# A five-stage image network on one core: the Fourier layer folded twice, row transfers split by channel block, the turn of a pass reordered

## Chip, core and metric

The kernel runs on one NeuronCore of a Trainium2 chip. The metric is the device time of one launch that computes all 64 images, in microseconds; lower is better.

## What is computed

`x` holds 64 images of 96 channels and 28 x 28 points (784 tokens), float32. Each image goes through five stages, one after the other; nothing passes between images.

```
x = L0(x)                       # routed conv block: 1x1 expansion 96 -> 576, 5x5 depthwise conv whose taps and
                                # projection are a softmax-weighted mix of 4 experts, squeeze-excite, projection to 96
x = x + L1(groupnorm(x))        # local 7x7 window attention with top 8, then a small dense layer
t = t + L2_attn(layernorm(t))   # Fourier layer, below
t = t + ffn(layernorm(t))       # dense 96 -> 384 -> 96, values rounded to 8-bit floats
t = t + linear_attention(layernorm(t)); t = t + ffn(layernorm(t))
```

The Fourier layer, with N = 784 tokens and 192 hidden channels:

```
h = relu(bn(x @ w1.T))
X = fft(h, axis=tokens, norm='ortho')
xr = relu(X.real * rd - X.imag * idg + rb)
xi = relu(X.imag * rd + X.real * idg + ib)
y = ifft(xr + 1j * xi, norm='ortho').real
o = bn(y @ w2.T)
```

## The kernel before

The work is a pipeline over images. A pass (one turn of `for nth in range(reps)` in every engine's program) runs stage a, the conv steps of image i; stage b, the excite and projection of L0, L1 and the Fourier layer of image i-1; and stage c, the two dense layers and the linear attention of image i-2. `nxt` says that a next image is prepared: its router and the first expansions. The main body is a Fori loop of five rounds with `reps=12`; eight further calls of `passes` fill and drain the pipeline. Each call of `passes` ends with a barrier of all engines. There are 64 passes with stage b.

Every engine's program is written out by hand in its own order and the engines meet by semaphores, named in `SEMS`: `pe.wait_ge(ready["hA"], ...)` waits for the instruction that increments `hA`. Each engine works strictly through its list, so a wait holds up everything written behind it on that engine.

**Expansion and conv.** 576 hidden channels form four blocks of 128 and a last one of 64. `expand` (L506, L510) makes one half of a block's rows as unit `("E", j)`: units 2n and 2n+1 belong to block n, unit 8 is the last block. ScalarE's `keep("E", j)` (L862) applies SiLU and writes the unit to `h1p` (two blocks at a time) or `h1x`. `move_rows(n)` (L377) then copies row groups from there to `hR` by DMA, in eight transfers issued by SP: `move_rows(0)` moves blocks 0 and 1 in one go for the next pass, `move_rows(2)` blocks 2 and 3, `move_rows(4)` the last. `conv` (L477) runs 90 steps in five steps for each of 18 pairs of channel groups; its weights `wmat` are built by GpSimd (L1434) and its sums leave PSUM by ScalarE (`keep("C", q)`, L853). Units share the two banks of PA in the order of the list `turns`; a unit waits until the one two places before it has been copied out.

Pairs 0 to 3 of the conv read block 0's rows and pairs 4 to 7 block 1's. Steps 0 to 9 stand at the head of a pass, the remainder between the other stages.

**The turn of a pass.** TensorE ends a pass with `contract(1)` (the last product of the second dense layer, `rest(19)`), then begins the next with unit E8, the transposes `turn_tokens` of `xh` (`rest(0)`, which waits for the Fourier layer's output and ScalarE's copy of `y`), conv steps 0 to 9, and `excite(0)` (L522), which needs the sums of all five blocks after ScalarE's `silu_conv` (L877). Then E4, E5, `excite(1)` (L528), E6, E7 and the projection (L539), which needs `wps`, VectorE's product of the mixed projection weights `wpw` and the gate `sg`.

**The Fourier layer.** `fft` is two real matrices. Since cos is even and sin is odd in the token index, tokens t and 784-t are folded first: TensorE makes the 192 hidden channels of 4 x 99 tokens of the first half into PC and of the mirrored half into PB (L767), ScalarE writes relu of the first to `hA`, VectorE forms sum and difference `hE`, `hO` (L1367):

```
for part, folded in enumerate((hE, hO)):
    for j in range(NFT):
        m = pe.matmul(p[0:C, part, 0:NF], folded[:, j, half_c * C:(half_c + 1) * C],
                      cst["dft"][:, j, part * NF:(part + 1) * NF], ...)
```

NF is 393 and NFT 4, so that each of the two channel halves (first PC, then PB) takes eight matmuls of 393 columns (L782). ScalarE (L1064, L1065, L1069) and VectorE (L1379 to L1388) apply the complex mixing and relu on 96 x 393 tiles, `w2` follows (L799, part 1, then part 0), ScalarE copies to `U` (L1079, L1082), and `inverse` (L815) transforms back, again 4 matmuls of 393 columns for each part; between the pieces of its part 0 stand the products of the second dense layer (`xq`, `hq`). ScalarE scales part 1 to `odd`; VectorE combines it with `enh` in two additions (L1397, L1398) and adds part 0 in two more instructions (L1408, L1411), which write `xh`.

A float32 matmul shows as two instructions in the profile.

## Time and profile before

| | |
|---|---|
| median of three runs | 7378.57 us (7372.95 to 7382.24) |
| the profiled execution | 7378.01 us, span 7376.2 us |
| TensorE matmul | busy 6766.0 us, 92% of the span |
| TensorE weight load | 4381.2 us, 59% |
| VectorE | 4458.1 us, 60% |
| ScalarE | 3630.4 us, 49% |
| GpSimd | 2508.4 us, 34% |
| mean granted TensorE clock | 0.979 |
| DMA | 444.96 MB, mean 60 GB/s |

Busy time is the union of an engine's instructions. Instructions of TensorE overlap, so the duration of a merged row reaches a little into the next one; starts are the better measure. A pass begins again every 110 to 112 us inside the loop.

### The profile page before, as it was taken

To read this page: it belongs to the slowest core of one execution; us is meant where nothing else is said; L and a number is where in the kernel's file an instruction comes from. 1 tells how busy PE (TensorE), PEld (TensorE's weight loads), DVE (VectorE), ACT (ScalarE), POOL (GpSimd) and SP (SyncE) were. 2 spreads that over 40 slices of the span, in tenths; PEclk is the share of its full clock that TensorE was granted. 3 is DMA by queue.
4 is the path that set the end of the run, shared out by engine and by line. 5 is a ranking of instruction groups with operands and counts; after the bars stand their busy time and mean duration, and the time that the engine had idled before them with its cause. 6 is when DMAs were issued, how large, how long until landed. Compare 5 with 4: busy or idle time off the path is not lost. (4 is left out here: it accounts for less than half of the span.)

```text
span 7376.2 us, 129015 instructions
## 1 busy us (share of the span) xinstructions
PE 6766.0 (92%) x47744; PEld 4381.2 (59%) x47744; DVE 4458.1 (60%) x13541; ACT 3630.4 (49%) x8589; POOL 2508.4 (34%) x2575
## 2 busy tenths in 40 slices
PE   4899999999999999999999999999999999999996
PEld 3556665665656656566666656666566566566663
DVE  1566666665666656566666656656566566566664
ACT  2444554554455455445545544554554455455443
POOL 3333333333333333333333323333333333333330
PEclk9999999999999999999999999999999999999997
DMA  4233233232232232232332332323322322323320
GB/s 98 50 63 70 47 69 67 50 69 55 59 71 55 59 71 55 59 71 46 69 69 48 69 60 56 70 56 60 69 55 59 70 55 62 70 47 68 70 44 5
DMA packets 767417, 444.96 MB, mean 60 GB/s; under 512 B 375793, under 2 KB 753923, under 8 KB 766556
## 3 DMA queue, kind: packets, MB, share of 16 engines
q1 hardware_dynamic: 766754, 436.36, 29.4%
q8 instruction: 387, 6.34, 0.4%
q14 instruction: 276, 2.26, 0.1%
HBM read 25.01 MB, written 19.27 MB: 6 GB/s over the span
## 5 line engine op out<-in xcount | busy, mean ns | idle before, releaser
L1434 POOL TENSOR_TENSOR wmat<-c_diag,kerg 128x320 f32<-128x320 f32 x2304 | 2161.1, 965 | 3243.7 <-PE PA L477 2157.8
L477 PE MATMUL PA<-hR,wmat 128*64 128x196 f32 x23040 | 2254.0, 341 | 57.0 <-DMA hR<-h1p 34.0
L477 PEld LDWEIGHTS PA<-hR,wmat 128*64 128x64 f32 x23040 | 1586.3, 139 | 683.1 <-issue 344.9
L853 ACT ACTIVATE accR<-PA 128x392 f32<-128x392 f32 x576 | 287.0, 498 | 1109.1 <-PE PA L477 1095.6
L539 PE MATMUL PB<-accC,wps 128*96 128x448 f32 (+3 forms) x1280 | 466.6, 505 | 1.2 <-DVE wps L1135 1.2
L506 PE MATMUL PA<-xcur,c_exp_w 96*128 96x392 f32 x1024 | 419.7, 523 | 15.4 <-ACT h1p L862 1.3
L862 ACT ACTIVATE h1p<-PA,bn 128x392 f32<-128x392 f32 x512 | 343.0, 678 | 140.0 <-PE PA L506 140.0
L815 PE MATMUL PB<-c_idft,sq 99*96 99x393 f32 (+1 forms) x1024 | 382.0, 495 | 0.0
L1309 DVE TENSOR_TENSOR big<-PC,c_mask 112x308 f32<-112x308 f32 (+2 forms) x448 | 201.4, 449 | 291.6 <-PE PC L683 287.7
L782 PE MATMUL PC<-c_dft,big 99*96 99x393 f32 x1024 | 355.1, 499 | 2.0 <-DVE big L1367 2.0
L1129 DVE TENSOR_TENSOR sg<-PB,c_se_b 128x5 f32<-128x5 f32 x64 | 10.5, 165 | 572.8 <-PE PB L528 572.8
L539 PEld LDWEIGHTS PB<-accC,wps 128*96 128x96 f32 (+1 forms) x1280 | 193.1, 162 | 268.6 <-issue 202.3
L877 ACT ACTIVATE accC<-accC,bn 128x784 f32<-128x784 f32 (+1 forms) x320 | 328.8, 1032 | 48.0 <-issue 22.9
L782 PE MATMUL PB<-c_dft,big 99*96 99x393 f32 x1024 | 348.7, 492 | 0.0
L720 PE MATMUL PB<-big,vT 112*96 112x112 f32 (+1 forms) x2432 | 316.1, 267 | 29.1 <-ACT big L1034 29.0
L918 ACT ACTIVATE room<-PD 128x784 f16<-128x784 f32 x320 | 263.0, 822 | 162.0 <-PE PD L444 162.0
L1183 DVE BATCH_NORM_STATS2 st<-PD 98x6 f32<-98x96 f32 x1536 | 271.0, 248 | 85.3 <-PE PD L546 85.3
L1199 DVE TENSOR_SCALAR xt<-PD,r,nm 98x96 f32<-98x96 f32 x1024 | 308.4, 367 | 2.4
L683 PE MATMUL PC<-v 96*112 96x308 f32 (+2 forms) x896 | 293.0, 421 | 5.0 <-ACT v L999 0.6
L1225 DVE TENSOR_SCALAR room<-room,b1q 128x784 f16<-128x784 f16 x384 | 160.5, 418 | 220.6 <-ACT room L918 220.6
L720 PEld LDWEIGHTS PB<-big,vT 112*96 112x96 f32 (+1 forms) x2432 | 259.7, 163 | 52.1 <-ACT big L1034 44.0
L1336 DVE SCALAR_TENSOR_TENSOR big<-big 112x308 f32<-112x308 f32 (+2 forms) x448 | 285.8, 704 | 0.0
(221 smaller groups left out, 11361.0 us busy)
## 6 DMA issues: line engine op xcount, KB each, us to landing
hR<-h1p SPq DMA_DIRECT2D x1024, 212.0 KB, 4.6
accC<-accR SPq DMA_DIRECT2D x512, 196.0 KB, 3.4
hR<-h1x SPq DMA_DIRECT2D x512, 53.0 KB, 4.1
kerg<-kernp SPq DMA_DIRECT2D x512, 50.0 KB, 2.4
xcur<-in_x SPq DMA_DIRECT2D x64, 294.0 KB, 3.6
out_dram<-xw SPq DMA_DIRECT2D x64, 294.0 KB, 2.6
accC<-accR SPq DMA_DIRECT2D x128, 98.0 KB, 2.6
c_dft<-in_dft SPq DMA_DIRECT2D x1, 1215.8 KB
```

Of the source, the lines that this page charges most:

```text
L477: ins = pe.matmul(PA[64 * t:64 * t + 64, bank("C", q), p % 2 * CW:(p % 2 + 1) * CW], wmat[:, p % WSLOTS, t, dx].rearrange("p c r -> p (c r ...
L506: ins = pe.matmul(dst, cst["exp_w"][:, j // 2 * 128:j // 2 * 128 + 128], phase_rows(xcur[:], j % 2), start=True, stop=True)
L539: m = pe.matmul(PB[0:C, r, 0:ACOL[r]], wps[0:kept, n, :], data, start=(n == 0), stop=(n == NB - 1))
L683: pe.matmul(PC[0:TT, t % 2, 0:kn], v[:, t * TT:(t + 1) * TT], v[:, k0:k0 + kn], start=True, stop=True).then_inc(ready["sims"], 1)
L720: m = pe.matmul(PB[0:C, t // 4, (t % 4) * TT:(t % 4 + 1) * TT], vT[0:n, t - 1 + j, :], pT[0:n, t, j, :], start=(j == js[0]), stop=(j == js ...
L782: m = pe.matmul(p[0:C, part, 0:NF], folded[:, j, half_c * C:(half_c + 1) * C], cst["dft"][:, j, part * NF:(part + 1) * NF], start=(j == 0) ...
L815: m = pe.matmul(PB[0:C, part, 0:NF], U[0:fn, part * NFT + j, :], cst["idft"][0:fn, part * NFT + j, :], start=(j == 0), stop=(j == NFT - 1))
L853: A(accR[:, n % ASLOTS, :], src, ACT.Identity).then_inc(ready["kept"], 1)
L862: A(hidden_rows(n), src.rearrange("p (s y x) -> p s y x", s=2, x=W), ACT.Silu, scale=bn1[:, 0, blk:blk + 1], bias=bn1[:, 1, blk:blk + 1]). ...
L877: m = A(y, y, ACT.Silu, scale=bn2[0:rows, 0, n:n + 1], bias=bn2[0:rows, 1, n:n + 1], accum_out=ssum[0:rows, n:n + 1])
L1199: m = dve.tensor_scalar(to[:, t, 0:C], p[0:KT, t // 4, t % 4 * C:(t % 4 + 1) * C], r[:, t:t + 1], nm[:, t:t + 1], ALU.mult, ALU.add)
L1434: m = gp.tensor_tensor(wmat[:, p % WSLOTS, t], cst["diag"][:].unsqueeze(1).unsqueeze(3).to_broadcast([128, K5, GC, ROUT]), taps.unsqueeze( ...
```

## The change

1. *Fourier layer.* The even and odd frequencies are now separate, too. The four token groups (first quarter, second quarter, and the mirrors of each) are laid out so that quarter t and its partner 392-t stand side by side: `xl` has four groups of 2 x 99 tokens. VectorE makes sum and difference as before (into the new tile `pairs`) and of each again sum and difference (into `folds`). Each quarter q is then two matmuls of 197 or 196 columns instead of four of 393. The inverse makes the contributions of even and odd frequencies to 197 tokens apart, again two matmuls of 197 columns each; `unfold` forms their sum and difference, with ScalarE's scaled copy `odd_k`, and the output needs two more additions. The tables `dft` and `idft` have half the size.
2. *Row transfers.* For the next pass's blocks 0 and 1, eight transfers each of half the size (`move_first_rows`), on two semaphores; conv step 0 waits for block 0's alone, step 20 for block 1's. E0, E1, E2, E3 run in this order. ScalarE's copy of E4 waits for block 0's rows, that of E6 for block 1's.
3. *The turn.* E8 now stands at the end of a pass, between the inverse's last piece and `contract(1)`. The next pass begins with conv steps 0 to 9, and `turn_tokens` of `xh` follows them.
4. *VectorE's and ScalarE's lists.* `mix_projections` moves from behind the layer norm to the head of the pass; `route(1)` moves ahead of the fold (VectorE) and ahead of the layer norm's scaling (ScalarE). `U` is written by one copy for each part instead of two.

The diff, cut to its core:

```
-            turns = [("E", 8), ("C", 0)] + [("E", j) for j in (4, 5, 6, 7)] + [("C", q) for q in range(1, 6)] \
-                + [("R", 0)] + [("C", q) for q in range(6, NQUAD)] + [("E", j) for j in (0, 2, 1, 3)]
+            turns = [("C", 0)] + [("E", j) for j in (4, 5, 6, 7)] + [("C", q) for q in range(1, 6)] \
+                + [("R", 0)] + [("C", q) for q in range(6, NQUAD)] + [("E", j) for j in FIRST]
...
+                        def move_first_rows(n):
+                            for s in (2, 3, 6, 7, 0, 1, 4, 5):
+                                if s in (2, 0):
+                                    sp.wait_ge(ready["kept"], at["kept"] + emptied("E", 2 * n + (s == 0)))
+                                sp.dma_start(hR[s::RIN, n:16:2, 0:RUN], group_rows(n, s)[:, n, :]).then_inc(ready[f"rows_moved{n}"], 16)
...
-                                    if nth and p == 0:
-                                        pe.wait_ge(ready["rows_moved0"], at["rows_moved0"])
+                                    if nth and p in (0, 4):
+                                        pe.wait_ge(ready[f"rows_moved{p // 4}"], at[f"rows_moved{p // 4}"])
...
-                        expand((8,))
+                        conv(10)
                         rest(0)
-                        conv(10)
                         excite(0)
...
-                            pe.wait_ge(ready["folded"], at["folded"] + 2)
                             for half_c, p in enumerate((PC, PB)):
-                                for part, folded in enumerate((hE, hO)):
-                                    for j in range(NFT):
-                                        m = pe.matmul(p[0:C, part, 0:NF], folded[:, j, half_c * C:(half_c + 1) * C],
-                                                      cst["dft"][:, j, part * NF:(part + 1) * NF],
-                                                      start=(j == 0), stop=(j == NFT - 1))
+                                for q in range(4):
+                                    part, k0, kn = q // 2, q % 2 * NEV, NEV - q % 2
+                                    if half_c == 0:
+                                        pe.wait_ge(ready["folded"], at["folded"] + q + 2 + q // 2)
+                                    for j in (0, 1):
+                                        m = pe.matmul(p[0:C, part, k0:k0 + kn], folds[:, q, j * FH + half_c * C:j * FH + half_c * C + C],
+                                                      cst["dft"][:, j, part * NF + k0:part * NF + k0 + kn],
+                                                      start=(j == 0), stop=(j == 1))
...
                             for j in js:
-                                fn = min(FT, NF - j * FT)
-                                m = pe.matmul(PB[0:C, part, 0:NF], U[0:fn, part * NFT + j, :], cst["idft"][0:fn, part * NFT + j, :],
-                                              start=(j == 0), stop=(j == NFT - 1))
+                                fn = FTILES[j][1]
+                                m = pe.matmul(PB[0:C, part, j // 2 * NEV:(j // 2 + 1) * NEV], U[0:fn, part * NFT + j, :],
+                                              cst["idft"][0:fn, part * NFT + j, :], start=(j % 2 == 0), stop=(j % 2 == 1))
...
-                        expand((0, 2, 1, 3))
+                        expand((0, 1, 2, 3))
...
                         inverse(0, (2, 3))
+                        expand((8,))
                         rest(19)
...
+                        keep("E", (8,))
+                        if b:
+                            act.wait_ge(ready["inverse"], at["inverse"] + 2)
+                            A(odd_k[0], PB[0:C, 0, NEV:2 * NEV], ACT.Identity, scale=bnf[:, 0, 0:1]).then_inc(ready["odd_k"], 1)
                         silu_conv((0, 1, 2))
...
+                        mix_projections()
                         excite()
...
-                            for folded, op in ((hE, ALU.add), (hO, ALU.subtract)):
-                                dve.scalar_tensor_tensor(folded.rearrange("p (b j) c -> p b (j c)", b=2), PB[0:FT, :, 0:2 * FH], 0.0,
+                            for kind, op in enumerate((ALU.add, ALU.subtract)):
+                                dve.scalar_tensor_tensor(pairs[:, kind], PB[0:FT, :, 0:2 * FH], 0.0,
                                                          hA[:].rearrange("p (b j) c -> p b (j c)", b=2), ALU.max, op)\
                                    .then_inc(ready["folded"], 1)
-                        route(1)
+                                dve.wait_ge(ready["folded"], at["folded"] + 3 * kind + 1)
+                                for q, op in enumerate((ALU.add, ALU.subtract)):
+                                    dve.tensor_tensor(folds[:, 2 * kind + q], pairs[:, kind, 0], pairs[:, kind, 1], op)\
+                                       .then_inc(ready["folded"], 1)
...
+                        def unfold(part):
+                            dve.wait_ge(ready["inverse"], at["inverse"] + 2 - part)
+                            dve.wait_ge(ready["odd_k"], at["odd_k"] + 2 - part)
+                            for low, op in enumerate((ALU.add, ALU.subtract)):
+                                m = dve.scalar_tensor_tensor(unfolded[part][:, low], PB[0:C, part, 0:NEV], bnf[:, 0, 0:1], odd_k[part],
+                                                             ALU.mult, op)
+                            m.then_inc(ready["sides"], 1)
+                            dve.wait_ge(ready["sides"], at["sides"] + 4 - 3 * part)
```

How the lists read at three places. TensorE at the turn of a pass inside the loop, before (L815 inverse, L444 the dense products, L510 E8, L546 the transposes, L477 conv steps at two rows a step, L522 `excite(0)`):

```order
L815 MATMUL PB<-c_idft,sq 96x393
L444 MATMUL PD<-xq,w1q 128x392 x2
L815 MATMUL PB<-c_idft,sq 96x393 x2
L444 MATMUL PD<-room,w2q 96x392 x6
L510 MATMUL PA<-xcur,c_exp_w 64x392 x2
L546 MATMUL PD<-c_ident,xh 98x96 x8
L477 MATMUL PA<-hR,wmat 64x196 x20
L522 MATMUL PB<-ssum,c_se_w 24x1 x5
```

The same place in the changed kernel:

```order
L830 MATMUL PB<-c_idft,sq 96x197
L459 MATMUL PD<-xq,w1q 128x392 x2
L830 MATMUL PB<-c_idft,sq 96x197 x2
L525 MATMUL PA<-xcur,c_exp_w 64x392 x2
L459 MATMUL PD<-room,w2q 96x392 x6
L492 MATMUL PA<-hR,wmat 64x196 x20
L561 MATMUL PD<-c_ident,xh 98x96 x8
L537 MATMUL PB<-ssum,c_se_w 24x1 x5
```

E8 has moved ahead of the last contraction and the conv steps ahead of the transposes. VectorE from the layer norm's last copy to the mixing of the Fourier layer, before:

```order
L1359 COPY xl<-PB 96x392
L1118 TENSOR_SCALAR wpw<-c_pw,rw 128x480
L1121 SCALAR_TENSOR_TENSOR wpw<-c_pw,rw,wpw 128x480 x3
L1238 TENSOR_TENSOR kvm<-PD,c_heads 96x96
L1367 SCALAR_TENSOR_TENSOR big<-PB,rn 99x768 x2
L1151 RECIPROCAL rwr<-rws 128x1
L1153 TENSOR_SCALAR rw<-rwe,rwr 128x4
L1154 TENSOR_SCALAR rw<-rwe,rwr 128x4
L1162 TENSOR_SCALAR kernp<-c_dw,rw 128x5x25
L1165 SCALAR_TENSOR_TENSOR kernp<-c_dw,rw,kernp 128x5x25 x3
L1379 SCALAR_TENSOR_TENSOR big<-PC,c_f_mix,big 96x393
```

And in the changed kernel:

```order
L1380 COPY xl<-PB 96x2x196
L1160 TENSOR_SCALAR rw<-rw 128x4
L1172 RECIPROCAL rwr<-rws 128x1
L1174 TENSOR_SCALAR rw<-rwe,rwr 128x4
L1182 TENSOR_SCALAR kernp<-c_dw,rw 128x5x25
L1185 SCALAR_TENSOR_TENSOR kernp<-c_dw,rw,kernp 128x5x25 x3
L1258 TENSOR_TENSOR kvm<-PD,c_heads 96x96
L1389 SCALAR_TENSOR_TENSOR pairs<-PB,rn 99x768
L1394 TENSOR_TENSOR big<-pairs 99x384 x2
L1389 SCALAR_TENSOR_TENSOR pairs<-PB,rn 99x768
L1394 TENSOR_TENSOR big<-pairs 99x384 x2
L1404 SCALAR_TENSOR_TENSOR big<-PC,c_f_mix,big 96x393
```

The `wpw` mix is gone from here, the router's part stands ahead of the fold, and four additions are new. SP at the end of a pass with its waits, before:

```order
L389 DMA accC<-accR 32x4x392 [waits kept]
L385 DMA accC<-accR 32x4x196 [waits kept]
L385 DMA accC<-accR 32x4x196
L377 DMA hR<-h1p 16x16x212 [waits kept]
L377 DMA hR<-h1p 16x16x212 x3
```

In the changed kernel, where this group of four stands four times, twice for each block:

```order
L402 DMA accC<-accR 32x4x392 [waits kept]
L398 DMA accC<-accR 32x4x196 [waits kept]
L398 DMA accC<-accR 32x4x196
L391 DMA hR<-h1p 16x8x212 [waits kept]
L391 DMA hR<-h1p 16x8x212 x3
```

Each transfer has half the groups, and there are twice as many.

## Rows read from the trace of the kernel before

**Rows 1.** The page's costliest groups: busy, mean ns | idle before, releaser

```profile
L862 ACT ACTIVATE h1p<-PA,bn 128x392 f32<-128x392 f32 x512 | 343.0, 678 | 140.0 <-PE PA L506 140.0
...
L782 PE MATMUL PC<-c_dft,big 99*96 99x393 f32 x1024 | 355.1, 499 | 2.0 <-DVE big L1367 2.0
```

**Rows 2.** Timeline of TensorE, one pass: start, duration, line, tile, [idle before]

```profile
3141.56 1.54 PE L767 MATMUL PC<-wf,xl 97*99 97x192 f32 x8
...
3146.57 5.52 PE L782 MATMUL PC<-c_dft,big 99*96 99x393 f32 x16
...
3160.34 1.63 PE L799 MATMUL PC<-c_f_w,big 96*99 96x96 f32 x16
...
3163.86 2.81 PE L815 MATMUL PB<-c_idft,sq 99*96 99x393 f32 x8
...
3171.65 0.51 PE L444 MATMUL PD<-xq,w1q 96*128 96x392 fp8e5 x2 [0.25 <-ACT xq L932]
...
3176.01 0.53 PE L444 MATMUL PD<-room,w2q 128*96 128x392 fp8e5 x2 [0.40 <-DVE room L1228]
3176.47 0.88 PE L510 MATMUL PA<-xcur,c_exp_w 96*64 96x392 f32 x4
3178.36 0.84 PE L546 MATMUL PD<-c_ident,xh 96*98 96x96 f32 x8 [1.01 <-ACT y L950]
3179.66 5.22 PE L477 MATMUL PA<-hR,wmat 128*64 128x196 f32 x40 [0.46 <-DMA hR<-h1p]
3184.81 0.49 PE L522 MATMUL PB<-ssum,c_se_w 128*24 128x1 f32 x10
```

**Rows 3.** Timeline of TensorE, the same stretch of another pass

```profile
1927.54 1.63 PE L799 MATMUL PC<-c_f_w,big 96*99 96x96 f32 x16
...
1946.82 3.54 PE L477 MATMUL PA<-hR,wmat 128*64 128x196 f32 x40 [0.42 <-DMA hR<-h1p]
1950.29 0.50 PE L522 MATMUL PB<-ssum,c_se_w 128*24 128x1 f32 x10
```

**Rows 4.** Windows: length, busy of PE, PEld, DVE, ACT, POOL, granted clock, DMA

```profile
3180.00:3182.00 2.00, 2.00 (x16) 1.49 (x14) 0.00 (x0) 0.83 (x3) 0.00 (x0) 0.50 0.50 151
```

**Rows 5.** Timeline of VectorE, the pass of rows 2

```profile
3141.66 2.23 DVE L1121 SCALAR_TENSOR_TENSOR wpw<-c_pw,rw,wpw 128x480 f32<-128x480 f32 x3
...
3144.69 1.82 DVE L1367 SCALAR_TENSOR_TENSOR big<-PB,rn 99x768 f32<-99x768 f32 x2 [0.64 <-PE PB L767]
...
3152.13 0.62 DVE L1379 SCALAR_TENSOR_TENSOR big<-PC,c_f_mix,big 96x393 f32<-96x393 f32 x1 [3.62 <-PE PC L782]
...
3157.58 0.62 DVE L1379 SCALAR_TENSOR_TENSOR big<-PB,c_f_mix,big 96x393 f32<-96x393 f32 x1 [2.28 <-PE PB L782]
...
3159.72 1.04 DVE L1388 SCALAR_TENSOR_TENSOR big<-big 96x393 f32<-96x393 f32 x2
...
3168.62 0.57 DVE L1397 TENSOR_TENSOR ln_t<-enh,v 96x393 f32<-96x393 f32 x1 [0.68 <-ACT v L1087]
...
3178.71 0.97 DVE L1235 TENSOR_TENSOR xw<-xw,y 96x784 f32<-96x784 f32 x1
...
3188.06 0.17 DVE L1129 TENSOR_TENSOR sg<-PB,c_se_b 128x5 f32<-128x5 f32 x1 [8.38 <-PE PB L528]
```

**Rows 6.** Timeline of ScalarE, the pass of rows 2

```profile
3165.35 1.28 ACT L928 ACT_TABLE_LOAD   x1
...
3174.34 1.04 ACT L877 ACTIVATE accC<-accC,bn 128x784 f32<-128x784 f32 x1
...
3180.08 0.19 ACT L877 ACTIVATION_READ_ACCUMULATOR accC<-accC,bn 64x1 f32 x1
```

**Rows 7.** Timeline of SP's queue, and DMA issues: KB each, us to landing

```profile
3169.11 5.29 SPq L377 DMA_DIRECT2D hR<-h1p  x8
...
3197.29 5.06 SPq L377 DMA_DIRECT2D hR<-h1x  x8
...
hR<-h1p SPq DMA_DIRECT2D x1024, 212.0 KB, 4.6
```

More of the change, by code:

```diff
@@ L1043, in _ @@
                         keep("C", (6,))
+                        route(1)
                         rest(7)
@@ L1402, in _ @@
                         if b:
-                            dve.wait_ge(ready["inverse"], at["inverse"] + 2)
                             if c:
@@ L1513, in shape_constants @@
     import numpy as np
[L1514 removed]
+    n = np.arange(2 * FT)
+    k = np.concatenate([np.arange(0, NF, 2), np.arange(1, NF, 2)])
     ang = 2 * np.pi * (np.outer(n, k) % T) / T
     scale = 1 / np.sqrt(T)
[L1518 to L1523 removed]
+    ends = np.where((k == 0) | (k == NF - 1), 0.5, 1.0)
+    dft = np.concatenate([np.cos(ang), np.sin(ang)], 1) * scale
+    dft = dft.reshape(2, FT, 2 * NF).transpose(1, 0, 2)
+    idft = np.zeros((FT, 2 * NFT, NEV))
+    ang = ang[:NEV].T
     for part, m in enumerate((-np.cos(ang), -np.sin(ang))):
         m = m * ends[:, None] * scale
[L1526 to L1528 removed]
+        for j, (k0, kn) in enumerate(FTILES):
+            idft[:kn, part * NFT + j] = m[k0:k0 + kn]
     mask = np.full((TT, WIN), NEG)
```

149 lines of the change are left out of this document (71 added, 78 removed).

## The prediction

> **What bounds the kernel now.** The page's busy shares come first: TensorE leads, so I read its timeline over one whole pass (one image; the Fori body holds twelve) and looked for idle time. Of the two families the change halves, the forward transform (L782) shows 5.5 us for the half that goes to PC [rows 1] and the same again for PB, 11 us of a pass of about 111, and the inverse (L815) 2.8 us for four matmuls, so 5.5 us for its eight [rows 2]. Their cost goes by columns: 393 columns take about 0.68 us per matmul (two instructions). From the first expansion on, TensorE waits often: for `xq`, for `hq`, 1.01 us for ScalarE's `y`, 0.46 us for the row transfers, and `excite(0)` (L522) starts 24.47 us after the projection (L799) [rows 2]. In another pass the same stretch takes 22.75 us: the ten conv steps need 3.54 us there and 5.22 us here [rows 2, 3], because the clock granted here stood at half (1.2 GHz) from 3180 to 3182 us [rows 4]. So: dense work through the transform, then a chain of ScalarE, VectorE and SP at the turn of the pass. The gain has to be traced through both.
>
> **Forward transform.** Removed: half the columns of 16 matmuls. Nearest row for 192 columns with 99-column weights is L767, 1.54 us for four matmuls, 0.38 each with the pipeline's tail counted [rows 2]; scaling 5.5/8 by 197/393 gives 0.345. I take 0.35: a half takes 2.8 us instead of 5.4. Added on VectorE: four `tensor_tensor` of 384 columns, each near L1397's 393 (0.57 us, starts some 0.5 apart) [rows 5]; bounds 0.45 and 0.62, I take 0.5. The fold L1367 starts at 3144.69 and takes 0.91 per instruction. New: fold 1 to 3145.6, its two sums at 3146.1 and 3146.6, fold 2 to 3147.5, its sums at 3148.1 and 3148.6. TensorE wants the first at 3146.57 as before [rows 2], runs two quarters to 3148.0, waits 0.2, and ends the first half at 3149.6, the second at 3152.5 (before: VectorE starts on the halves at 3152.13 and 3157.58, 0.2 us after their ends [rows 5]). The mixing stays 393 wide: six VectorE instructions, 3.2 us per half; the sine part is ready 2.66 us after the first of them starts (3157.58 to the end of the first L1388 at 3160.24) [rows 5]. Half 0 now runs 3149.8 to 3153.0, half 1 starts there, its sine part is ready at 3155.6. TensorE's own work between (2.96 us) would let L799 start at 3155.5. So L799 moves from 3160.34 to 3155.7: **4.6 us gained**, where the columns alone gave 5.2. `route(1)` moves ahead of the fold on VectorE (some 2.1 us, between the `xl` copy and `kvm`); it takes the place of the `wpw` mix, about 2.7 us (2.23 for three of its four instructions [rows 5]), so nothing is delayed.
>
> The Trainium skill, VectorE: DVE Perf Modes, section on the TRN2 errata, says that each instruction with SBUF sources pays a fixed extra and asks for tiles of 512 elements or more, which speaks against four more of 384; its fp32 `tensor_tensor` formula, (N+151)/0.96, gives an estimate of 0.557 us. The trace's 0.57 agrees; with no overlap of successive starts the first half would end 0.25 us later, and the sum shrink by 14 us over 55 passes.
>
> **From L799 to `excite(0)`**, in us after L799, before from [rows 2, 6]. The inverse's first part starts at 3.52 and takes 1.4 instead of some 2.65. E0 follows at 4.9 (was 6.2), but ScalarE's table load ends at 6.29 as before [rows 6], so its copy runs 6.3 to 7.0 (0.68 [rows 1]); E2 and E3 wait for the copies of E0 and E1 and end at 8.75 (was 9.56). From there the chain through `xq`, the hidden copies and `hq` is as long as before and starts 0.8 earlier: the last contraction ends at 15.3 (was 16.1), with 0.7, 0.4 and 0.6 us of idle in front of it. So of 2.6 us saved in the inverse 0.8 arrives. E8 (0.88 us [rows 2]) goes into the idle time before that contraction. Its ScalarE copy and the new `odd_k` copy (0.4 to 0.6) stand ahead of `silu_conv`, whose first instruction moves from 14.0 to about 14.95; five of them and the `y` copy end 5.93 later, as before (3174.34 to 3180.27 [rows 6]): 20.9. The ten conv steps start at 15.35 instead of 19.3, and end by 18.9; `turn_tokens` 0.7 more; then TensorE waits 1.2 us for ScalarE. `excite(0)` at **20.9**, against 22.75 in a fast pass and 24.47 in the other [rows 2, 3]: 1.8 or 3.5 gained. If the half clock falls on the conv steps again, 15.35 + 5.2 + 0.8 = 21.4, so only 0.5 of it is felt.
>
> Cover that can go: the `wpw` mix (2.7 us) now stands at the head of VectorE's pass. `y`'s two additions there end near 20.3 (they follow the `y` copy, which shifts with `silu_conv`), the mix ends at 23.0, and `sg` is due at 20.9 + 3.25 = 24.15 (before: 3184.81 to 3188.06 [rows 2, 5]). 1.1 us of margin; without it the delay would pass one to one to the projections. Queued behind it are `wps`, the token statistics and both `layer0_out`.
>
> **Row transfers.** SP needs 5.29 us to issue eight, 0.66 each, and 5.06 us for eight of a quarter of the size (`h1x`); one of the large ones lands 4.6 us after its issue [rows 7]. Now sixteen halves. Block 0's eight: from 7.0 to 12.3, the last issued at 11.65 and landed by 14.3 to 16.3 (half the bytes; the upper end is the whole one's 4.6). The conv can start as late as 16.65 without moving `excite(0)`. Block 1's: issued to 17.6, landed by 21.6; first wanted by ScalarE's copy of E6 at about 24.5. Nothing shown, at this price.
>
> The Trainium skill, DMA: Bandwidth & Descriptors, Rules for kernel authors, asks to coalesce small transfers into large ones, since under 64 KB one pays mostly overhead. A half here is 106 KB and the issue time of the rows above hardly depends on size, so the trace has the split cost eight more issues and little else; that rule is the ground of the rival on transfers below.
>
> **Sum.** A fast pass gains 4.6 + 1.8 = 6.4, one with the half clock 4.6 + 3.5 = 8.1. Both kinds are common, and half clock will cost something afterwards too: I take 7.0. 64 passes carry this work; 5 x 11 = 55 run into a next one inside the loop: 385 us. The other nine end at a barrier, where only the forward part counts, less up to 1 us for a later end: 9 x 4 = 36. The first three passes end on the row transfers and pay 5.3 us each for the longer issue: -15 (two constant tables halve; not credited). Total 406 off the profiled execution's 7378 (span 7376.2 and 1.8 around it; the median is 7378.57): **6970**.
>
> **The rivals.**
> 1. *Half clock in the open* (0.20). The tail keeps short waits, and one more of 1.2 us ahead of `excite(0)`. If each pass loses what the 5.22 against 3.54 shows, 1.7 us [rows 2, 3], where nothing hides it, a pass gains 4.7 to 5.5: 7060 to 7100 at the worst, 7040 in the middle. For it: the half clock already follows the waits at the turn [rows 4]. Against: TensorE now has conv steps there.
> 2. *The tail gives more* (0.12). Slow stretches vanish because conv steps replace waits: 8.1 in nearly all passes, 445 + 36 - 15 = 466: 6910.
> 3. *VectorE on the path* (0.12). Sums at 0.62, 0.1 us per own wait, and the 1.1 us margin of the mix gone: 0.5 + 0.5 us per pass, 55 in all: 7025.
> 4. *Weights bound the narrow matmuls* (0.02). If 197 columns took as long as 393, the forward would only gain VectorE work: about 7370. L767 at 0.38 each speaks against it.
> 5. *Slower, by the transfers* (0.03). Sixteen issues must land before E6's copy at 24.5. At 1.32 us per issue, twice the row, block 1 lands at 7.0 + 21.1 + 4.6 = 32.7: 8.2 us late in each pass against 7.0 gained, 66 us slower: 7445. It decides at 1.25 us per issue; measured is 0.66.
>
> The forecast itself, 6.4 to 7.6 a pass, 6935 to 7005: 0.51. The range takes in rival 2 and most of 1 and 3: 6895 to 7075. A measurement here tells about 0.2%, 15 us, from no change: faster 0.95, same 0.02, slower 0.03.
>
> **What would show it.** L797 (the forward) near 2.9 us per eight matmuls; a wait of about 0.2 us before the third quarter; L814 (L799 before) about 14.1 us after the first L780 (L767 before, 18.8); the third expansion waiting for E0's copy; the last contraction ending 15.3 after it; conv steps straight behind, then about 1 us idle before `excite(0)`, released by ScalarE. Wrong if VectorE's `sg` comes late, if the conv waits for `hR`, or if the granted clock's mean falls below 0.979.

## The result and the profile after

The changed kernel takes 7182.78 us (median of 4 runs, 7177.17 to 7185.40) against 7378.86 us before: ratio 0.9734, 95% interval 0.9717 to 0.9751. It is 196 us faster. The forecast was 6970 us with a range of 6895 to 7075, so it was too hopeful by 213 us.

The profiled execution has a span of 7178.9 us and a mean granted clock of 0.959 (0.979 before). The costliest groups of its page, which answer to [rows 1], with the mixing on VectorE, whose group stands under the page's list (columns as there):

```profile
L554 PE MATMUL PB<-accC,wps 128*96 128x448 f32 (+3 forms) x1280 | 535.1, 564 | 1.2 <-DVE wps L1154 1.2
L521 PE MATMUL PA<-xcur,c_exp_w 96*128 96x392 f32 x1024 | 490.7, 602 | 43.2 <-ACT h1p L879 42.7
...
L1413 DVE SCALAR_TENSOR_TENSOR big<-big 96x393 f32<-96x393 f32 x256 | 249.5, 1013 | 0.0
...
L797 PE MATMUL PC<-c_dft,big 99*96 99x197 f32 (+1 forms) x1024 | 198.3, 336 | 12.3 <-DVE big L1394 12.3
```

The transform L797 costs what was forecast: 198.3 us where L782 had 355.1. But two groups that the change doesn't touch are dearer: the projections L554 (0.564 us each) and the expansions L521 (0.602). And one instruction of L1413, 0.593 before, takes 1.01 us.

TensorE's timeline of one pass after, to be held against [rows 2] and [rows 3]:

```profile
3382.97 1.54 PE L780 MATMUL PC<-wf,xl 97*99 97x192 f32 x8
...
3387.97 1.50 PE L797 MATMUL PC<-c_dft,big 99*96 99x197 f32 x8
3389.63 1.57 PE L797 MATMUL PC<-c_dft,big 99*96 99x197 f32 x8 [0.17 <-DVE big L1394]
...
3391.21 2.83 PE L797 MATMUL PB<-c_dft,big 99*96 99x197 f32 x16
...
3398.40 1.63 PE L814 MATMUL PC<-c_f_w,big 96*99 96x96 f32 x16 [1.57 <-DVE big L1413]
3400.55 0.87 PE L561 MATMUL PD<-c_ident,xw 96*98 96x96 f32 x8 [0.52 <-DVE xw L1261]
...
3414.37 3.54 PE L492 MATMUL PA<-hR,wmat 128*64 128x196 f32 x40
3417.92 0.84 PE L561 MATMUL PD<-c_ident,xh 96*98 96x96 f32 x8
3419.88 0.49 PE L537 MATMUL PB<-ssum,c_se_w 128*24 128x1 f32 x10 [1.12 <-ACT accC L894]
3420.30 1.58 PE L521 MATMUL PA<-xcur,c_exp_w 96*128 96x392 f32 x4
3421.82 2.01 PE L543 MATMUL PB<-z,c_se_w 24*128 24x1 f32 x10
3423.76 2.98 PE L521 MATMUL PA<-xcur,c_exp_w 96*128 96x392 f32 x4
3426.53 8.47 PE L554 MATMUL PB<-accC,wps 128*96 128x448 f32 x20
```

Two things are to be seen. `L814` starts 15.43 us after L780, not 14.1: 1.57 us of that is a wait for VectorE's L1413. And from `excite(0)` (L537) to the end of L554 it is 15.12 us. Before, the same stretch takes 11.81 us, from L522 at 3184.81 [rows 2] to the end of this row:

```profile
3189.37 7.25 PE L539 MATMUL PB<-accC,wps 128*96 128x448 f32 x20
```

The conv steps ahead of it take 3.54 us after, at the full clock. Windows of two us after (columns as in [rows 4]):

```profile
3419.00:3421.00 2.00, 1.12 (x12) 0.88 (x13) 2.00 (x2) 1.46 (x4) 1.75 (x2) 1.00 0.10 30
3421.00:3423.00 2.00, 2.00 (x10) 1.37 (x9) 1.89 (x4) 1.34 (x2) 0.00 (x0) 0.79 0.43 121
3423.00:3425.00 2.00, 2.00 (x6) 1.58 (x7) 1.14 (x4) 0.21 (x1) 0.00 (x0) 0.50 0.00 0
3425.00:3427.00 2.00, 2.00 (x4) 0.91 (x3) 1.93 (x16) 0.90 (x2) 0.00 (x0) 0.50 0.00 0
3427.00:3429.00 2.00, 2.00 (x4) 0.79 (x3) 0.00 (x0) 1.74 (x2) 0.00 (x0) 0.51 0.12 24
```

The granted clock is full through the wait and half (1.2 GHz) from about 3422 to 3429. The records of these traces know only these two levels, so a mean clock c gives the time at half clock, 2(1 - c) x span: 310 us before, 589 us after. Half of it is lost work, 155 and 294 us; as a loss of time this is an estimate, since TensorE also waits in part of it.

Not every pass is like this one. From the start of `excite(0)` to the end of the projection, over the 64 passes of each profiled execution:

| profiled execution | under 12.3 us | 12.3 to 14.5 | over 14.5 | half clock within, us |
|---|---|---|---|---|
| before | 62 | 2 | 0 | 12 |
| after | 8 | 16 | 40 | 337 |
| after, wait filled | 38 | 16 | 10 | 128 |
| after, both edits | 36 | 19 | 9 | 131 |
| turn only | 9 | 2 | 53 | 391 |
| turn only, wait filled | 36 | 4 | 24 | 182 |

(The edits of the last four rows follow below.) All 64 stretches together take 760 us before and 918 after, 158 us more.

VectorE and GpSimd in the same pass (start, duration, line, tile):

```profile
3392.85 0.61 DVE L1408 SCALAR_TENSOR_TENSOR big<-PC,c_f_mix,big 96x393 f32<-96x393 f32 x1
3393.38 2.35 DVE L1413 SCALAR_TENSOR_TENSOR big<-big 96x393 f32<-96x393 f32 x2
...
3397.79 1.76 DVE L1413 SCALAR_TENSOR_TENSOR big<-big 96x393 f32<-96x393 f32 x2
```
```profile
3392.31 4.21 POOL L1467 TENSOR_TENSOR wmat<-c_diag,kerg 128x320 f32<-128x320 f32 x4 [11.83 <-DMA kerg<-kernp]
3396.93 2.19 POOL L1467 TENSOR_TENSOR wmat<-c_diag,kerg 128x320 f32<-128x320 f32 x2 [0.41 <-PE PA L492]
```

GpSimd now mixes the next pass's `wmat` while VectorE mixes the spectrum. L1413's pair takes 2.35 and 1.76 us where L1388's took 1.04 [rows 5]. GpSimd's instructions are longer, too: 1.05 and 1.10 us each in these two rows, where one at 3379.56, ahead of the mixing, took 0.92. L1408, which reads one source from PSUM, keeps its 0.61 beside the same GpSimd work.

### The profile page after: what moved, and what is told of

Its sections match the earlier page's. It is cut to its first block and busy times, and to the rows that moved or that the text cites. A ratio compares the mean times of both kernels' runs of the same rounds, so it can differ in the third digit from the quotient of the medians.

```text
span 7178.9 us, 130046 instructions
## 1 busy us (share of the span) xinstructions
PE 6418.0 (89%) x47744; PEld 4436.0 (62%) x47744; DVE 4859.2 (68%) x14055; ACT 3626.6 (51%) x8525; POOL 2600.9 (36%) x2576
## 5 line engine op out<-in xcount | busy, mean ns | idle before, releaser
L1467 POOL TENSOR_TENSOR wmat<-c_diag,kerg 128x320 f32<-128x320 f32 x2304 | 2251.2, 1004 | 2740.7 <-PE PA L492 1968.3
L492 PE MATMUL PA<-hR,wmat 128*64 128x196 f32 x23040 | 2212.6, 336 | 119.8 <-PEq L1496 51.9
L554 PE MATMUL PB<-accC,wps 128*96 128x448 f32 (+3 forms) x1280 | 535.1, 564 | 1.2 <-DVE wps L1154 1.2
L521 PE MATMUL PA<-xcur,c_exp_w 96*128 96x392 f32 x1024 | 490.7, 602 | 43.2 <-ACT h1p L879 42.7
L554 PEld LDWEIGHTS PB<-accC,wps 128*96 128x96 f32 (+1 forms) x1280 | 224.5, 187 | 332.7 <-issue 282.2
L1195 DVE SCALAR_TENSOR_TENSOR x<-PB,bn,xsh 96x448 f32<-96x448 f32 (+1 forms) x128 | 79.6, 622 | 451.3 <-PE PB L554 451.3
L1478 POOL TENSOR_SCALAR xsh<-xcur,bn 96x784 f32<-96x784 f32 x64 | 58.6, 916 | 890.7 <-DVE x L1195 890.7
L521 PEld LDWEIGHTS PA<-xcur,c_exp_w 96*128 96x128 f32 x1024 | 198.9, 217 | 197.5 <-ACT h1p L879 121.2
L814 PE MATMUL PC<-c_f_w,big 96*99 96x96 f32 (+2 forms) x2048 | 209.6, 257 | 94.0 <-DVE big L1413 94.0
L1484 POOL TENSOR_TENSOR v<-enh,x 96x784 f32<-96x784 f32 x64 | 120.4, 1881 | 454.4 <-DVE enh L1368 454.4
```

The source lines that it names most:

```text
L492: ins = pe.matmul(PA[64 * t:64 * t + 64, bank("C", q), p % 2 * CW:(p % 2 + 1) * CW], wmat[:, p % WSLOTS, t, dx].rearrange("p c r -> p (c r ...
L521: ins = pe.matmul(dst, cst["exp_w"][:, j // 2 * 128:j // 2 * 128 + 128], phase_rows(xcur[:], j % 2), start=True, stop=True)
L554: m = pe.matmul(PB[0:C, r, 0:ACOL[r]], wps[0:kept, n, :], data, start=(n == 0), stop=(n == NB - 1))
L1467: m = gp.tensor_tensor(wmat[:, p % WSLOTS, t], cst["diag"][:].unsqueeze(1).unsqueeze(3).to_broadcast([128, K5, GC, ROUT]), taps.unsqueeze( ...
```

## The experiments

Theory A: the order at the turn brings half clock behind `excite(0)`, and that is on the path. Theory B: `route(1)`, moved ahead, starts GpSimd's `wmat` beside VectorE's mixing and slows it. All times below are medians; "clock" is the mean granted clock of the profiled execution, which need not be the median one; the kernel before was 7376 to 7380 us in each group. "Filled" means that two matmuls whose product is used nowhere stand in a wait of TensorE, "held" that GpSimd may begin with the next `wmat` only when `xw` is written, "the routing's part" is point 4 of the change without the copy of `U`. A line of code has a number of its own in each kernel: L817 and L1416 of the kernel with both edits are L814 and L1413 of the kernel after.

| kernel | us | ratio [95%] | clock |
|---|---|---|---|
| before, second fold only | 7075 | 0.9589 [0.9573, 0.9605] | 0.970 |
| before, turn only | 7468 | 1.0127 [1.0110, 1.0144] | 0.961 |
| before, half transfers only | 7318 | 0.9917 [0.9900, 0.9933] | 0.983 |
| turn only, wait filled | 7352 | 0.9948 [0.9925, 0.9971] | 0.975 |
| fold only, wait filled | 7044 | 0.9547 [0.9531, 0.9563] | 0.980 |
| after, without the routing's part | 7097 | 0.9625 [0.9591, 0.9659] | 0.960 |
| the same, wait filled | 7012 | 0.9509 [0.9493, 0.9525] | 0.973 |
| fold and routing, old turn | 7187 | 0.9756 [0.9735, 0.9778] | 0.967 |
| the same, GpSimd held | 7055 | 0.9558 [0.9541, 0.9574] | 0.970 |
| the same, half transfers, wait filled | 6996 | 0.9478 [0.9463, 0.9494] | 0.977 |
| **after** | 7183 | 0.9734 [0.9717, 0.9751] | 0.959 |
| after, wait filled | 7094 | 0.9626 [0.9606, 0.9646] | 0.972 |
| after, same work behind `excite(0)` | 7189 | 0.9752 [0.9735, 0.9768] | 0.968 |
| after, unit 4 ahead of `excite(0)` | 7113 | 0.9647 [0.9631, 0.9663] | 0.964 |
| after, GpSimd held | 7102 | 0.9626 [0.9610, 0.9642] | 0.964 |
| after, both (held, filled) | **6955** | 0.9420 [0.9405, 0.9436] | 0.974 |
| both, and two more waits filled | 6953 | 0.9422 [0.9406, 0.9437] | 0.976 |
| held, unit 4 ahead | 6987 | 0.9481 [0.9465, 0.9497] | 0.972 |
| held, unit 4 ahead, rest filled | 6959 | 0.9444 [0.9428, 0.9460] | 0.974 |

**The wait ahead of `excite(0)` filled.** In the kernel after:

```diff
                         rest(0)
+                        if c and nxt:
+                            for hf, cols in ((0, HALF), (1, HALF // 2)):
+                                pe.matmul(PC[:, hf, 0:cols], cst["exp_w"][:, 0:128], xcur[:, 0:cols], start=True, stop=True)
                         excite(0)
```

> The kernel after, with two float32 matmuls (392 and 196 columns) added between the conv steps and `excite(0)`; their product is used nowhere. They should take about 1.0 us of the 1.12 us that TensorE waits there in a pass. Theory A: the waits around `excite(0)` let the granted clock fall, and the 15.05 us from `excite(0)` to the end of the long contraction L554 (11.75 before) hold 3.3 us of half clock. Then the stretch comes back towards 12 us, a pass gains up to 3 us, and 64 passes give up to 190 us: ratio to before 0.95 to 0.965. If the earlier waits of the turn (for E2, `xq`, the hidden copies) are enough by themselves, the stretch stays near 15 us and the time within 0.3% of the kernel after (0.9734). Theory B (VectorE slowed beside GpSimd) expects no change in L814's wait for VectorE, 1.57 us.

Measured 7094 us, 88 less, with more instructions than the kernel after. The clock rose to 0.972: 2 x 0.028 x 7094.8 = 397 us at half clock, 192 fewer, whose half is 96. One of its passes (L650 are the added matmuls) shows the whole stretch at the full clock, 11.82 us from L537 to the end of L554:

```profile
3274.81 1.18 PE L650 MATMUL PC<-xcur,c_exp_w 96*128 96x392 f32 x4
3276.09 0.49 PE L537 MATMUL PB<-ssum,c_se_w 128*24 128x1 f32 x10
3276.52 1.58 PE L521 MATMUL PA<-xcur,c_exp_w 96*128 96x392 f32 x4
3278.03 1.27 PE L543 MATMUL PB<-z,c_se_w 24*128 24x1 f32 x10
3279.24 1.58 PE L521 MATMUL PA<-xcur,c_exp_w 96*128 96x392 f32 x4
3280.66 7.25 PE L554 MATMUL PB<-accC,wps 128*96 128x448 f32 x20
```

L543 back from 2.01 to 1.27 us and L554 from 8.47 to 7.25 are the clock. Of the 64 passes 38 look like this one, and 10 are still over 14.5 us. So theory A holds in part: filling this wait takes 209 of the 337 us of half clock out of the stretch, not all.

**GpSimd held back.**

```diff
                         matrices(range(16, PAIRS))
+                        if c and nxt:
+                            gp.wait_ge(ready["lin_out"], at["lin_out"] + 1)
                         matrices(range(WSLOTS), of_next=True)
```

> The kernel after, but GpSimd holds back the mixing of the next pass's `wmat` until VectorE has written `xw` of this pass (it waits for `lin_out`). Theory B: GpSimd's four `wmat` instructions now run beside VectorE's spectrum mixing and slow it. Then L1413 returns from 2.35 and 1.76 us to about 1.04 us for two instructions, the wait ahead of L814 falls from 1.57 to about 0.4 us, that ahead of L561 by 0.5 us, and a pass gains 1.3 to 1.8 us: 70 to 115 us in all, ratio to before 0.958 to 0.964. If the two don't disturb each other, the wait stays and the time is that of the kernel after (0.9734). Moving `wmat` to the pass's turn could slow VectorE there instead; then L1137 and L1255 take longer than 1.1 and 1.58 us and part of the gain is lost.

Measured 7102 us (7060 to 7104), 81 less. The mixing group, and TensorE's waits (us in total, times, longest) of this kernel:

```profile
L1413 DVE SCALAR_TENSOR_TENSOR big<-big 96x393 f32<-96x393 f32 x256 | 133.5, 562 | 0.0
```
```profile
PE PC L814 <- DVE big L1413: 19.3, 64, 2.1
```

After had 249.5 us and this wait:

```profile
PE PC L814 <- DVE big L1413: 94.0, 64, 2.3
...
PE PB L537 <- ACT accC L894: 61.6, 55, 1.1
...
PE PD L561 <- DVE xw L1261: 31.0, 59, 1.1
...
PE PD L568 <- DVE xt L1219: 10.6, 3, 5.4
```

L561's wait falls from 31.0 to 1.1 us as well. But the held `wmat` now stands beside VectorE's next layer norm, and a wait there has grown:

```profile
PE PD L568 <- DVE xt L1219: 32.5, 60, 5.4
```

Of 105 us of waits that go, 22 come back, 83 in all, and 81 us is the gain. Theory B holds. The profiled execution, 7058.4 us, is 120 us shorter than the one of the kernel after; it ran at a clock of 0.964, the other four executions of this kernel (7094.5 to 7103.9 us) at 0.954 to 0.957. Between the two profiled executions the time at half clock falls by 72 us, whose half, 36 us, makes the 120 with the 83. (The expectations count weight loads' waits in as well, so their totals of 211, 142 and 62 us answer to 94.0, 59.3 and 19.3 of the matmuls alone.)

**Fold alone, turn alone, half transfers alone**, each on the kernel before. The fold alone takes the new `folds`, `unfold` and tables, and leaves `turns`, `route(1)` and `move_rows` as they were. The turn alone is the new `turns`, `conv(10)` ahead of `rest(0)`, `expand((8,))` at the end, and the sixteen transfers. The transfers alone:

```diff
-                            move_rows(0)
+                            move_first_rows(0)
+                            move_first_rows(1)
```

> The kernel before with the Fourier part of the change alone (the second fold): the routing, the rows' transfers and the order at the turn stay as before. By the prediction's terms the forward part gives 4.6 us per pass and the inverse 0.8: about 5.4 us on 55 passes, 300 us, ratio 0.960, if VectorE is as fast as before. Theory B: GpSimd's `wmat` stays where it was, L1388's pair keeps near 1.04 us, and L799 comes 14.1 to 14.4 us after L767 (15.4 in the kernel after). Theory A says that the half clock comes with the new order at the turn: then the stretch from `excite(0)` to the end of L529's long contraction stays near 11.75 us here. Rival to A: the shorter transforms alone make TensorE's work sparser and cost it, and the stretch lengthens here too.

> The kernel before with the turn of the pass alone: sixteen half transfers, the last block's expansion closing a pass, the turn after the first conv steps; no second fold, routing as before. The prediction gave the order about 1.0 us per pass in a fast pass and 2.7 in one with the half clock (of 1.8 and 3.5 for the whole tail, less 0.8 from the inverse): 55 to 150 us faster, ratio 0.98 to 0.99. Theory A: the half clock now falls behind `excite(0)` in nearly all passes and costs 3.3 us against the 1.7 us that it cost on the conv steps in part of the passes before: then the stretch to the end of the long contraction is near 15 us and the kernel is within 1% of before, perhaps slower (0.995 to 1.015).

> The kernel before with the first two blocks' row transfers issued as sixteen halves, and nothing else of the change. The prediction costs it at nothing in the loop and 5.3 us in each of the first three passes: 0.999 to 1.003. The conv steps now wait for block 0's eight alone, so the 0.46 us wait for the transfers goes. Rival (its fifth): the transfers make the kernel slower; then the turn's 1.27% is in this run, 1.008 or above, and theory A is wrong on what makes the turn slower.

The fold alone gives 302 us, as its terms had it. The turn alone is 91 us *slower* than before, and the transfers in it are a gain of 62 us by themselves, so the order of the turn costs 151 us. I had expected nothing of the transfers (0.999 to 1.003, measured 0.9917). The halves gain in part because `conv` no longer waits for rows. TensorE's waits for rows before, and with the halves:

```profile
PE PA L477 <- DMA hR<-h1p: 34.0, 54, 2.9
```
```profile
PE PA L484 <- DMA hR<-h1p: 1.9, 1, 1.9
```

The turn alone has the stretch behind `excite(0)` like the kernel after (L531 to L548 there), 15.15 us against the 11.8 of the order before:

```profile
3442.91 0.49 PE L531 MATMUL PB<-ssum,c_se_w 128*24 128x1 f32 x10 [1.12 <-ACT accC L887]
...
3449.07 8.99 PE L548 MATMUL PB<-accC,wps 128*96 128x448 f32 x20
```

**The wait filled in the turn alone and in the fold alone**, with the same two matmuls (ahead of `excite(0)`; in the old order ahead of `rest(0)`, where `y` is waited for).

> The kernel before with the turn alone (which measured 1.0127) and the two idle-filling matmuls ahead of `excite(0)`. Theory A: what makes the turn slower is the half clock behind `excite(0)`, 585 us of it in the profile against 312 before. With the idle time filled the stretch of 15.05 us falls to 11.8 to 13.5 us and the kernel gains 90 to 150 us: ratio 0.993 to 1.001. Rival: the order itself is slower (later copies, later y), and the fill gives under 30 us: 1.009 or above.

> The kernel before with the second fold alone (0.9589) and the same two matmuls placed ahead of the turn L551, where TensorE waits 1.32 us for ScalarE's `y` and where the ten conv steps then took 5.12 us at the half clock in a profiled pass. Theory A in the old order: the conv steps return to 3.54 us in the passes that show it, about half of them, 0.8 us per pass: 50 us, ratio 0.951 to 0.954. If the half clock there comes from the earlier waits, nothing changes (0.958 to 0.960).

The turn gets 116 us back and its clock rises from 0.961 to 0.975; in the old order 31 us come. The wait costs more clock in the new order, where ten one-column matmuls and single expansions follow it, than in the old one, where 40 dense conv instructions do. That this is the reason is not shown: the two waits also differ in length (1.12 and 1.32 us) and in what precedes them.

**The routing's part**, taken back from the kernel after, or put on the fold in the old turn. The first, cut to the moves in VectorE's list (ScalarE's `route(1)` and the waits go with them):

```diff
-                        mix_projections()
                         excite()
...
-                        route(1)
+                        mix_projections()
                         rest(10)
...
+                        route(1)
```

> The kernel after with the routing's part alone taken back (the `wpw` mix ahead of the fold again, `route(1)` behind it, so that GpSimd's next `wmat` starts later); fold and turn stay. Theory B: L1413's instruction goes back from 1.01 to about 0.56 us, but the mix and the routing stand on VectorE between TensorE's hidden rows and the mixing again; in the kernel with the fold alone, which has the same order there, the wait for the mixing is 142 us in all, against 211 after and 62 with GpSimd held back. So the routing's part as built is worth about -70 us here, and this kernel comes to 7110, ratio 0.960 to 0.968. Without the disturbance between the two engines the routing's new place could only help, and this kernel would be slower than after: above 0.975.

> The kernel before with the second fold and the routing's part, GpSimd free, old turn and old transfers. Theory B without the turn: L1413's counterpart takes about 1.0 us again, the wait ahead of the mixing's contraction is near 211 us in all, and against the kernel with GpSimd held back (0.9558, 7055 us) it loses 60 to 120 us: ratio 0.964 to 0.972. If the disturbance needs the new turn, it is at 0.956.

> The kernel before with the second fold and the routing's part, GpSimd held back until `xw` is written, and the old turn with the old eight transfers. The fold alone measured 0.9589; the wait ahead of the mixing's contraction should fall from 142 to about 62 us, so 80 us faster: about 6995 us, ratio 0.946 to 0.950. If the turn were a gain, as the prediction has it, the kernel after with GpSimd held back (0.9626) would be the faster of the two.

> The kernel after without the routing's part (0.9625) and with the two idle-filling matmuls ahead of `excite(0)`. If the half clock's loss is the same whatever the routing does, the fill gives 88 to 145 us, as in the kernel after (88) or beside the held GpSimd (147): ratio 0.943 to 0.951. Together with the kernel that has the routing's part, GpSimd held back and the fill (0.942) it shows what the routing's part is worth once nothing disturbs it: 0 to 60 us.

With GpSimd free the routing's part costs 112 us in the old turn (7075 to 7187) and 86 us in the new one (7097 to 7183). With GpSimd held it gives some 20 (7075 to 7055; the intervals overlap), and 57 in the new turn with the wait filled (7012 to 6955). So the disturbance is 133 us in the old turn, more than the 60 to 120 expected, and needs neither the new turn nor its clock. TensorE's waits make 87 us of it (for the mixing 97.7 to 20.0, for `xw` 31.0 to 1.1, less 20.5 of the new wait for the layer norm). Without the routing's part the fill gives 85 us (7097 to 7012), at the lower end of what was expected. The group of the mixing in the old turn, GpSimd free:

```profile
L1403 DVE SCALAR_TENSOR_TENSOR big<-big 96x393 f32<-96x393 f32 x256 | 252.5, 1024 | 0.0
```

The held kernel missed its expectation, 7055 and not 6995: against the fold alone the wait of TensorE's matmuls for the mixing falls only by 39 us (59.3 to 20.0), and I had counted the weight loads' too; and the wait for the layer norm's `xt` grows by 21 (10.5 to 31.2). That leaves some 19, beside the 20 measured. The turn's sign also hangs on the clock: held and unfilled, the new turn is 47 us slower than the old (7102, 7055), although it has the half transfers, too.

**Both edits, and more of them.**

> The kernel after with both earlier edits: the two idle-filling matmuls ahead of `excite(0)`, and GpSimd's next `wmat` held back until `xw` is written. Alone they gave 88 and 82 us. Theories A and B are of two places of the pass, the stretch behind `excite(0)` and the one ahead of L817's contraction; if both hold, the gains add: 7183 - 88 - 82 = about 7015 us, ratio 0.949 to 0.953. If one loss hides the other (a slot that is gained only once), the ratio stays at 0.956 to 0.962.

> The kernel after with GpSimd held back and the wait ahead of `excite(0)` filled (0.942), and two more matmuls whose product is used nowhere: one of 392 columns between the second and third expansion (0.70 us idle there), one of 196 ahead of the hidden copies of the second feed-forward (0.58 us idle). Theory A: the idle time anywhere in the turn brings the half clock; 368 us of it are left in the profile of the kernel without these two, about 150 of them outside the ramp at either end of the loop. If these waits matter, half of that goes and the kernel gains 30 to 70 us: 0.933 to 0.939. If only the wait ahead of `excite(0)` matters, it is the same or slower by what the added work delays, 0.941 to 0.946.

> A version from the parts that measured as gains: the second fold, the routing's part with GpSimd held back, the row transfers in sixteen halves, the old turn, and the two matmuls in TensorE's wait for `y`. From 0.9589: 80 us for the routing's part, 59 us for the halves, 31 us for the filled wait, if they add: 6905 us, ratio 0.934 to 0.940. The last two both take half clock away, so they may not add: 6940, ratio 0.941. It should be faster than the new turn with both edits (6955 us, 0.942).

Both together give 228 us where they gave 88 and 81 alone: 6955 us, the fastest order found, 0.942 of before and 0.968 of after. In the medians they more than add (the expectation was 0.949 to 0.953). In the profiled executions they nearly add, 216 against 84 + 120: the median execution with GpSimd held alone runs at a lower clock (0.954) than the profiled one (0.964), and the grown wait for `xt`, 32.5 us there, is 10.9 with both; why is not shown. Filling two further waits changes nothing (6953), though the wait for E0's copy falls from 44.0 to 1.3 us. The old turn with all the gains is 41 us slower (6996), against what I expected: once the idle time is filled, the new order is the better one. TensorE in one pass of the kernel with both:

```profile
3278.52 1.54 PE L783 MATMUL PC<-wf,xl 97*99 97x192 f32 x8
...
3292.64 1.63 PE L817 MATMUL PC<-c_f_w,big 96*99 96x96 f32 x16 [0.26 <-DVE big L1416]
...
3313.39 0.49 PE L537 MATMUL PB<-ssum,c_se_w 128*24 128x1 f32 x10
...
3317.95 7.25 PE L554 MATMUL PB<-accC,wps 128*96 128x448 f32 x20
```

**Useful work, and work elsewhere.** The first kernel moves one step; the second places the two matmuls behind `excite(0)`.

```diff
                         rest(0)
+                        expand((4,))
                         excite(0)
-                        expand((4, 5))
+                        expand((5,))
```

> The kernel after with one step moved: block 2's first expansion (unit 4, one matmul of 392 columns, about 0.68 us) is issued ahead of `excite(0)` instead of behind it. The work is the same as in the kernel after. Theory A: it fills 0.68 of the 1.12 us of idle time, so 0.7 us per pass comes off TensorE's path, and the half clock behind `excite(0)` becomes shorter: 40 us for the step itself and up to 80 us more for the clock, ratio 0.957 to 0.968. If the idle-filling matmuls helped in another way than by the clock, 0.968 to 0.970 (the step alone). If moving the step delays ScalarE's copies, 0.973 or above.

> The same step moved and GpSimd held back until `xw` is written. The two idle-filling matmuls took the kernel with GpSimd held back from 0.9626 to 0.942. If the idle time is what counts, useful work in it gives the same clock and 0.7 us per pass besides: 0.936 to 0.945, at or below 6955 us. Rival: 0.44 us of idle time left ahead of `excite(0)` is enough for the half clock; then only the step's own 40 us come, 0.956 to 0.958.

> The kernel after with the two idle-filling matmuls behind `excite(0)` instead of ahead of it: the same added work (about 1.0 us at full clock), but the 1.12 us wait stays. Theory A (idle time brings the half clock): nothing is gained and 1.0 to 2.0 us per pass is lost, ratio 0.980 to 0.989. Rival (added work helps wherever it stands): at or below the kernel after, 0.973 or less.

> The kernel after with GpSimd held back, block 2's first expansion ahead of `excite(0)`, and one matmul of 196 columns (0.34 us, product used nowhere) behind that expansion, in the 0.43 us that TensorE still waits. The kernel without it measured 0.9481 (profiled execution 6957, median 6987). If the remaining idle time matters, 0.938 to 0.944, and it is the fastest version; if the wait for `wps` that now shows (0.39 us ahead of L554) sets the end, it stays at 0.948.

The moved step gives 70 us, and 114 with GpSimd held (7102 to 6987). Some 40 are the step's own (the wait ahead of `excite(0)` falls from 61.6 to 23.8 us), the rest clock by estimate: 0.959 to 0.964, and in the typical executions of the held pair 0.955 to 0.970. With GpSimd held I had expected 0.936 to 0.945, or 0.956 to 0.958 if only the step counted; 0.9481 lies between. The matmuls behind `excite(0)` cost nothing net (7189 against 7183; the intervals overlap), though they take 1.26 us per pass and the wait of 1.12 us stays. My expectation was 0.980 or more, so idle time alone is not what brings the half clock: added dense work behind the wait takes some of it away too (0.959 to 0.968). Held, with unit 4 ahead and the rest filled, is as fast as both (6959; the intervals of 0.9444 and 0.9420 overlap).

## Why the prediction missed

**The bound and the forward transform: right, but for VectorE.** The halves take 3.23 and 2.83 us (forecast 3.0 and 2.9), VectorE's sums 0.5 each, the wait ahead of the third quarter is 0.17 us (0.2). L814 was forecast 14.1 us after the first L780: it is 15.43 after, and 14.12 in the kernel with both edits. The first step that failed is "the mixing stays 393 wide: six VectorE instructions, 3.2 us per half". It took the durations of [rows 5] as fixed, while the same change moved `route(1)` ahead on VectorE. With it move `kerg`'s transfers and GpSimd's `wmat`, and the sum never looked at where these would fall. I wrote that "nothing is delayed". The price: waits of L814 fall from 94.0 to 20.6 us and of L561 from 31.0 to 1.1 us between the kernel after and the one with both edits, 103 us.

The Trainium skill, SBUF — State Buffer, section "Who interferes with whom", says that a VectorE instruction with two SBUF inputs contends with a GpSimd instruction that reads SBUF. By that rule the trace agrees: L1413 reads `big` twice and goes from 0.56 to 1.01 us, L1408 reads one input from PSUM and keeps 0.61. Read for the moved routing, the page would have named the rival that was missing.

**From the second projection to `excite(0)`: right.** Forecast 20.9 us after L814, it is 21.48 after, of which 0.52 is the L561 wait above, and 20.75 with both edits. The conv steps start 15.97 us after L814 (forecast 15.35, and the same 0.52 in it) and run at the full clock. E2 waits for the copy of E0, 0.70 us; about 1 us is idle ahead of `excite(0)`, released by ScalarE, as foretold.

**The sum: the clock's term was mis-sized, the second step that failed.** I wrote "half clock will cost something afterwards too: I take 7.0", between 6.4 and 8.1 a pass, so that half clock could only make the gain larger or smaller between a fast pass and a slow one. In fact it moved behind `excite(0)`, where nothing hides it: up to 3.3 us (15.1 against 11.8), over 14.5 us in 40 of 64 passes, 2.5 us a pass on average. Rival 1 named this mechanism, with 0.20, and was the right one in kind. Its 1.7 us per pass came from the conv steps, 5.22 against 3.54 [rows 2, 3], but a longer stretch, up to the end of L554, is slow. Its 7040 to 7100 is too low chiefly by the disturbance: with GpSimd held the kernel takes 7102. The sign given as a warning, a mean clock below 0.979, was the right one to look at: 0.959.

**The account.** Between the kernel after and the one with both edits lie 228 us. The waits for VectorE make 103. Half clock goes from 589 to 2 x 0.026 x 6962.8 = 362 us, whose half, 113 us, is the rest but for 12 us. Without these two losses the order comes to 6955 us, where the forecast was 6970. That this is so near is partly luck. The fold's own terms are borne out by a run (302 us against 300). But the kernel of 6955 us still has 362 us at half clock, 52 more than before, and the half transfers, forecast at a loss of 15 us, gave 62 when they stood alone.

**Transfers: no loss, as forecast, but the gain was left out.** TensorE waits for rows once after, 3.2 us. Rival 5 (slower by the transfers) is refuted: sixteen issues take 10.21 us, 0.64 each, and half of a transfer's bytes lands in 2.3 us. The prediction costed them at nothing in a pass and 15 us in the first three; alone they gain 62 us, 32 of them the wait for rows (34.0 to 1.9 us), 30 the clock (0.979 to 0.983: 310 to 249 us at half clock). This is the row that tells the cost of the split:

```profile
hR<-h1p SPq DMA_DIRECT2D x1024, 106.0 KB, 2.3
```

**VectorE's margin.** The cover of 1.1 us at the head of the pass was 0.5 to 0.6 us after, and no wait for `sg` shows. With unit 4 moved and GpSimd held it is gone: L554 waits for `wps` in 34 passes, 15.3 us in all. So rival 3 had the right engine, VectorE on the path, but not the place: its slow sums and late mix cost nothing here, the mixing did.

**What stays open.** Why the stretch behind the wait loses the clock in the new order and less often in the old one is shown only in part: filling the wait, dense work behind it and useful work ahead of it all help, and two other waits filled do not. Which property of TensorE's work decides is not settled. Nor is it why executions of one kernel differ in clock, as the five with GpSimd held do (0.954 to 0.964).

## What to carry to other kernels

When a step moves on one engine, follow what it releases to the last engine and ask beside what that work will now run: here a routing step of 2 us moved on VectorE set GpSimd against VectorE and cost 81 to 133 us. Durations taken from the trace before hold only while the neighbours stay. And a short wait can cost more than its length: the stretch behind 1.1 us of idle time was 2.5 us longer on average by half clock, and 0.7 us of useful work moved into it gave 70 us where the wait itself gave 38.

## What the runs showed of the hardware that I had not expected

- VectorE's SBUF-only `scalar_tensor_tensor` of 393 columns takes 0.56 us alone and 1.01 us (up to 1.28) beside GpSimd's `tensor_tensor`; with one source in PSUM it is 0.61 in both cases. GpSimd's instruction pays as well: the 303 of the kernel after that overlap an L1413 take 1.12 us on average (up to 1.36), the other 2001 take 0.99.
- Added matmuls can make a kernel faster: 244 instructions of L650, 72 us of TensorE time, and the kernel is 88 us shorter.
- A transfer cut in two halves took as long to issue, 0.64 us each (0.66 before), and landed in 2.3 us instead of 4.6.
